# A new order of the same operations on all five engines of a two-block transformer kernel

### Which function is being tuned?

```python
xn = layernorm(x)                                # x: 16 x 512 x 256, f32
# block 1: state-space mixer and gated FFN
r = rmsnorm(xn) * norm1_w
z, xBC, dt_raw = split(r @ in_proj_w.T)          # 512, 512+32, 8 columns
xBC = silu(conv_b + depthwise_conv4(xBC))
u, B, C = split(xBC); B, C = B/(|B|+eps), C/(|C|+eps)
dt = softplus(dt_raw + dt_bias); A = exp(A_log)
for t in range(512):                             # state w, ys: 8 heads x 64 x 16
    S = 1 / (1 + dt[t]**2 * A)
    w = S * (w - dt[t]*A*ys + dt[t]*B[t]*u[t])
    ys = ys + dt[t] * w
    o[t] = ys @ C[t]
h = xn + ((o + D*u) * silu(z)) @ out_proj_w.T
hn = rmsnorm(h) * norm2_w
a = h + (silu(hn @ gate_w.T) * (hn @ up_w.T)) @ down_w.T      # 704 wide
# block 2: 64 small networks of 16 hidden units each, on xn
s = xn @ Win + bin_
g = einsum(relu(s[..., None]*W1 + b1), W2) + b2
f = g @ Wout + bout
out = x + a + f
```

### What does the change do?

No operation is added or taken out. The five lists of calls are permuted, within the bounds of what must come before what, and BANK_JOBS gives most products another bank and place. The `table(...)` calls, eight before and after, also stand in other places. The core of the diff:

```diff
@@ sync @@
+            load(small_loads, ev["load_small"])
             load(late_loads, ev["load_late"])
-            load(small_loads, ev["load_small"])
...
-            decays_by_head(0)
-            sources_by_head(0)
             outputs_by_head(0, 0)
             outputs_by_head(0, 1)
+            decays_by_head(0)
             outputs_by_head(0, 2)
             outputs_by_head(0, 3)
+            sources_by_head(0)
@@ gpsimd @@
+            gate(0, 0)
+            gate(0, 1)
             source_products(1)
             source_features(1)
-            gate(0, 0)
-            gate(0, 1)
+            state_sources(1)
             gate(0, 2)
-            state_sources(1)
@@ scalar @@
+            table("silu")
+            table("silu")
+            table("trig")
             high_parts(HEAD)
             inputs(0, 0)
             inputs(0, 1)
             high_parts(REST)
-            table("log")
             constants()
+            spreader()
             tap(0, "BC")
-            spreader()
+            silu_bc(0)
             softplus(0)
+            tap(0, "u1")
+            tap(0, "u0")
+            tap(0, "u2")
+            squares(0)
+            feature_inputs(0, 0)
+            gate_input(0, 0)
+            logarithms(0)
+            high_bc(0)
+            feature_inputs(0, 1)
+            gate_input(0, 3)
+            tap(0, "u3")
+            tanh(0)
+            gate_input(0, 2)
+            read_input(0)
+            feature_inputs(1, 1)
+            feature_inputs(1, 0)
+            arctan(0)
             gate_input(0, 1)
-            tap(0, "u0")
-            logarithms(0)
-            feature_inputs(0, 0)
+            inputs(1, 0)
+            split_s(0)
+            silu_u(0)
+            token_squares(0)
+            inputs(1, 1)
+            trig(0)
+            exponentials(0)
...
-            table("silu")
-            silu_bc(0)
...
+            tanh(1)
             table("silu")
...
+            exponentials(1)
             arctan(1)
...
+            table("log")
             gates(0, 0)
...
             normed_hidden(1, 1)
+            gates(1, 1)
+            table("exp")
+            gates(1, 3)
+            table("trig")
             gates(1, 0)
-            gates(1, 1)
             gates(1, 2)
-            gates(1, 3)
+            feature_sums(1)
             gates(1, 4)
             last_gate(1)
+            table("log")
@@ vector @@
             convolution(0, "BC")
+            row_statistics(1)
             steps(0)
-            row_statistics(1)
-            sums(0)
             normed_rows(1)
             convolution(0, "u0", "u1")
             low_bc(0)
+            sums(0)
+            convolution(0, "u2", "u3")
             angles(0)
...
+            source_weights(0)
             time_features(0, 2)
...
+            window(0, 0)
+            window(0, 1)
+            read_side(1)
@@ tensor @@
             project(0, "BC")
             project(0, "dt")
+            project(0, "u2")
+            project(0, "u1")
+            project(0, "u3")
+            project(0, "u0")
+            feature_rows(0, 1)
+            feature_rows(0, 0)
...
+            hidden_units(0, 0)
+            state_increments(0, 0)
...
+            window_outputs(0, 0)
+            window_outputs(0, 1)
...
+            gate_up(1, "v4")
+            ffn_out(0, 3)
             gate_up(1, "v3")
-            gate_up(1, "v4")
             gate_up(1, "gv")
-            ffn_out(0, 3)
             ffn_out(1, 0)
             ffn_out(1, 1)
+            ffn_out(1, 3)
             ffn_out(1, 2)
-            ffn_out(1, 3)
```

More of the change, by code:

```diff
@@ L392, in _ @@
             load_gate_up()
-            decays_by_head(0)
-            sources_by_head(0)
             outputs_by_head(0, 0)
             outputs_by_head(0, 1)
+            decays_by_head(0)
             outputs_by_head(0, 2)
             outputs_by_head(0, 3)
+            sources_by_head(0)
             load_x_again(0)
-            decays_by_head(1)
[L401 to L405, removed]
+            sources_by_head(1)
+            outputs_by_head(1, 1)
+            outputs_by_head(1, 3)
+            outputs_by_head(1, 2)
+            outputs_by_head(1, 0)
+            decays_by_head(1)
             load_x_again(1)
@@ L409, in _ @@
             store(1, 0, 1)
+            store(1, 3, 3)
             store(1, 2, 2)
-            store(1, 3, 3)
             eng.wait_ge(ev["stored"][0], 16 * 2)
@@ L544, in _ @@
             layer_norm(1)
+            output_differences(0)
             norms(0)
             source_differences(0)
-            output_differences(0)
             source_products(0)
@@ L551, in _ @@
             norms(1)
+            source_differences(1)
             output_differences(1)
-            source_differences(1)
             split_gate_up(0)
             split_gate_up(1)
+            gate(0, 0)
+            gate(0, 1)
             source_products(1)
             source_features(1)
-            gate(0, 0)
-            gate(0, 1)
+            state_sources(1)
             gate(0, 2)
-            state_sources(1)
             gate(0, 3)
@@ L564, in _ @@
             residuals(0)
-            output_bias(0)
             gate(1, 0)
             gate(1, 1)
+            output_bias(0)
             gate(1, 2)
@@ L808, in _ @@
[L808 to L835, removed]
-            table("silu")
[L837 to L850, removed]
-            arctan(1)
[L852 to L856, removed]
-            tokens(0, 2)
-            read_input(1)
+            tap(0, "u1")
[4 more added lines that the diff above has]
+            gate_input(0, 0)
@@ new lines, in _ @@
+            selector()
+            scale_gate_up(0)
+            tokens(0, 0)
+            tap(1, "BC")
+            state_exponentials(0)
+            silu_z(0)
+            tap(1, "u1")
+            gate_input(1, 2)
+            gate_input(1, 0)
+            tap(1, "u0")
+            softplus(1)
+            silu_bc(1)
+            source_by_step(0, 0)
+            squares(1)
+            gate_input(1, 3)
+            high_bc(1)
+            gate_input(1, 1)
+            token_squares(1)
+            split_s(1)
@@ new lines, in _ @@
+            logarithms(1)
+            tokens(0, 1)
+            source_by_step(0, 1)
+            read_input(1)
+            tap(1, "u3")
+            tap(1, "u2")
+            scale_gate_up(1)
+            gate_up_high_parts(0)
+            gate_up_high_parts(1)
+            tanh(1)
+            table("silu")
+            exponentials(1)
+            arctan(1)
+            tokens(0, 2)
+            hidden_units(0, 0)
+            source_by_step(0, 2)
+            hidden_units(0, 4)
+            tokens(0, 3)
@@ L859, in _ @@
+            hidden_units(0, 5)
+            hidden_units(0, 1)
             trig(1)
-            source_by_step(0, 2)
-            table("exp")
-            exponentials(1)
             state_exponentials(1)
[L864 to L870, removed]
             hidden_units(0, 6)
             hidden_units(0, 2)
+            silu_u(1)
@@ L873, in _ @@
             hidden_units(0, 3)
             hidden_units(0, 7)
+            hidden_units(1, 0)
             tokens(1, 0)
+            hidden_units(1, 4)
             tokens(1, 1)
             hidden_squares(0, 0)
-            feature_sums(0)
-            hidden_units(1, 4)
-            hidden_units(1, 0)
             source_by_step(1, 0)
             hidden_squares(0, 1)
+            hidden_units(1, 5)
             hidden_units(1, 1)
-            hidden_units(1, 5)
+            source_by_step(1, 1)
@@ L885, in _ @@
+            silu_z(1)
             hidden_units(1, 6)
@@ L887, in _ @@
             normed_hidden(0, 1)
-            source_by_step(1, 1)
-            tokens(1, 2)
-            silu_z(1)
+            table("log")
             gates(0, 0)
-            gates(0, 1)
+            tokens(1, 3)
             gates(0, 2)
             source_by_step(1, 2)
+            tokens(1, 2)
+            hidden_units(1, 2)
+            feature_sums(0)
+            gates(0, 1)
             gates(0, 3)
[L896 to L899, removed]
             gates(0, 4)
-            feature_sums(1)
             last_gate(0)
             hidden_squares(1, 0)
+            hidden_units(1, 3)
             hidden_squares(1, 1)
+            hidden_units(1, 7)
             normed_hidden(1, 0)
             normed_hidden(1, 1)
+            gates(1, 1)
+            table("exp")
+            gates(1, 3)
+            table("trig")
             gates(1, 0)
-            gates(1, 1)
             gates(1, 2)
-            gates(1, 3)
+            feature_sums(1)
             gates(1, 4)
             last_gate(1)
+            table("log")
         @block.vector
@@ L1170, in _ @@
             low_bc(0)
+            sums(0)
+            convolution(0, "u2", "u3")
             angles(0)
             token_norms(0)
-            split_s(0)
+            low_parts(1, 1)
             low_parts(1, 0)
-            low_parts(1, 1)
             read_side(0)
```

(250 more changed lines are left out.)

5 lines of the change are left out of this document (removed), and 42 rows, old and new, of the table BANK_JOBS.

### What did one profiled run look like?

The page is one execution under the profiler, slowest core; times in us unless marked ns, Lnnn a source line. Parts: engine busy times, 40 slices in busy tenths (PEclk is TensorE's granted clock), DMA queues, the critical chain, the costliest instruction groups (busy, mean ns, idle before and its releaser), DMA issues.

```text
span 200.3 us, 2998 instructions; the slowest of 8 cores (197.6 to 200.3 us)
## 1 busy us (share of the span) xinstructions
PE 178.6 (89%) x1050; PEld 132.4 (66%) x1050; DVE 125.7 (63%) x254; ACT 102.1 (51%) x170; POOL 84.5 (42%) x80
## 2 busy tenths in 40 slices
PE   4679969499749979798999999999999999999994
PEld 2247837377428966654666876786666888888883
DVE  1689999999999899999961564362404143222211
ACT  0497698996899983593927537202342112312000
POOL 6599597969004946195830237400202038000000
PEclk9999999999975799999999999999999999999999
DMA  5912670055691000304470003000000001000111
GB/s 116 269 24 82 201 257 3 2 171 132 102 232 21 2 0 6 104 0 80 91 188 13 0 3 106 3 0 0 3 0 0 0 0 52 0 5 0 52 52 52
DMA packets 19359, 12.15 MB, mean 61 GB/s; under 512 B 11216, under 2 KB 18192, under 8 KB 19344
## 3 DMA queue, kind: packets, MB, share of 16 engines
q1 hardware_dynamic: 19344, 11.96, 22.9%
HBM read 7.24 MB, written 1.05 MB: 41 GB/s over the span
## 4 chain that ended last, share of the span: by engine, by line
PE 53%; DVE 35%; issue 7%; DMA 2%; ACT 1%; POOL 1%; SPq 0%; DVEq 0%; POOLq 0%
DVE uz L1021 7%; PE ps_a L1452 5%; PE ps_t L1452 3%; PE ps_k L1452 3%; DMA rows<-x 2%; DVE V L1095 2%; PE ps_o L1358 2%; PE ps_a L1358 2%; DVE bc L1021 2%; PE ps_t L1278 2%; PE ps_t L1430 2%; PE ps_a L1430 2%; PE ps_k L1278 2%; PE ps_o L1430 2%; PE ps_k L1430 2%
## 5 line engine op out<-in xcount | busy, mean ns | idle before, releaser
L519 POOL TENSOR_TENSOR uz<-yw,uz 128x512 f32<-128x512 f32 x8 | 11.5, 1452 | 28.9 <-DVE yw L977 27.5
L1278 PE MATMUL ps_a<-xrh,w_hi 128*128 128x512 f32 (+1 forms) x28 | 11.6, 414 | 3.9 <-DVE bc L1021 3.1
L447 POOL TENSOR_SCALAR res<-rows,mv,row_scale 128x256 f32<-128x256 f32 x8 | 12.4, 1557 | 0.0
L1278 PE MATMUL ps_k<-xrh,w_hi 128*128 128x512 f32 x26 | 11.2, 429 | 0.7 <-DVE w_lo L926 0.7
L1279 PE MATMUL ps_a<-xrh,w_lo 128*128 128x512 f32 (+1 forms) x28 | 11.3, 403 | 0.0
L615 ACT ACTIVATE rows<-ps_k,b,w 128x512 f32<-128x512 f32 x9 | 6.8, 771 | 8.6 <-PE ps_o L1358 6.0
L743 ACT ACT_TABLE_LOAD x8 | 10.3, 1283 | 0.1
L1279 PE MATMUL ps_k<-xrh,w_lo 128*128 128x512 f32 x26 | 10.3, 394 | 0.0
L1114 DVE TENSOR_TENSOR tf_all<-X,tf_all 128x512 f32<-128x512 f32 (+3 forms) x16 | 10.1, 686 | 0.0
L1278 PE MATMUL ps_t<-xrh,w_hi 128*128 128x512 f32 x24 | 9.9, 411 | 0.0
L1279 PE MATMUL ps_t<-xrh,w_lo 128*128 128x512 f32 x24 | 9.5, 396 | 0.0
(11 more groups left out here) (289 smaller groups left out, 520.9 us busy)
## 6 DMA issues: line engine op xcount, KB each, us to landing
rows<-wgu_t SPq DMA_DIRECT2D x1, 1408.0 KB, 7.2
rows<-x SPq DMA_DIRECT2D x4, 256.0 KB, 3.3
TFK<-wi_t SPq DMA_DIRECT2D x1, 1024.0 KB, 7.7
SFK<-SF SPq DMA_DIRECT2D x16, 64.0 KB, 2.1
TFK<-tf_all SPq DMA_DIRECT2D x4, 256.0 KB, 3.5
rows<-x SPq DMA_DIRECT2D x2, 512.0 KB, 4.1
wd<-wd_t SPq DMA_DIRECT2D x1, 768.0 KB, 6.8
TFK<-tf_all SPq DMA_DIRECT2D x4, 192.0 KB, 3.8
```

The costliest lines, as they stand in the source:

```text
L447: ins = nc.gpsimd.tensor_scalar(res[b][:, t], xt[:, t], mv[b][:, t, 0:1], rstd[b][:, t:t + 1], ALU.subtract, ALU.mult)
L519: pool_tt(zs[b][:, :, at], yw[:, w % 2], zs[b][:, :, at], ALU.mult).then_inc(ev["yg_done"][b], 1)
L1278: mm(ps[rows_out, :], w_hi[:, k, at], xrh[:, k], start=(k == 0), stop=False)
```

### How long did it take before?

| | us |
|---|---|
| median of 3 runs | 202.78 (202.37 to 220.92) |
| the profiled execution's own time | 202.17 |
| its span, slowest core | 200.3 (all cores 197.6 to 200.3) |
| TensorE matmul busy | 178.6 (89%) |
| VectorE busy | 125.7 (63%) |
| ScalarE busy | 102.1 (51%) |
| GpSimd busy | 84.5 (42%) |

### What did the forecast say?

The prediction took VectorE to bound the kernel up to about 93 us and TensorE after, with ScalarE's table loads deciding the change: 202.8 + 3 + 3 + 1 - 2 = 207.8 us, predicted as 208, range 198 to 218 us.

### Did it help?

Change in run time: +6.4%.

| | before | new order |
|---|---|---|
| median of 4 runs | 203.46 us | 216.10 us (215.38 to 216.71) |
| ratio of the times | | 1.0639, 95% interval 1.0566 to 1.0713 |
| profiled execution, its own time | 202.17 us | 216.23 us |
| its span, slowest core | 200.3 us | 214.5 us (all cores 211.0 to 214.5) |
| span, median of the cores | 199.3 us | 212.8 us |

The two medians of the new order are over the 32 cores of its four runs. Those before are of 26 cores of eight executions, of the trace and of the runs beside the experiments.

The account below looks back on a forecast made before the run.

Parts of the forecast that it names:

- two regimes: Whole kernel: VectorE almost never idle up to about 93 us while TensorE has gaps; from there TensorE always busy.
- the number of loads and the engine: ScalarE's list: some 15 to 20 more table loads, at least 8 in the first 100 us, about 10 us more ScalarE.
- the price of each batch's delay: Softplus and angle scan: batch 0's step sizes near 23 us, scan about 37.5; net loss about 3 us for each batch.
- moved work fills TensorE's gaps: TensorE's early gaps: hidden units and window outputs of batch 0 that move ahead fill them, 2 us back.
- the last gate's eviction: End of the kernel: this eviction no longer hides behind an output product, 1 us lost.

### Why the forecast had the direction right and the size too small

**The cause.** The new order is slower mainly because ScalarE's list changes function, and so table, far more often in the first half, on an engine for which TensorE now waits: 22 table loads of 1.283 us in the first 115 us instead of 9 (29 in all instead of 9). With only the written loads moved in the new order, 13 loads fewer, the core span, at the median, fell from 212.8 to 206.3 us; with ScalarE's list also regrouped in three places it fell to 203.6; the old kernel has 199.3. So changes of ScalarE's list alone took back 9.2 of 13.5 us. Loads put into the old order, 11 of them in the first 105 us, cost 6.1 us. TensorE's own list has a part in how these delays show, for it now asks earlier for results of ScalarE. It was never put back, so how much that alone would have given is not shown.

**Right: two regimes.** It was said that the kernel is bound by VectorE up to about 93 us and by TensorE from there, and that the order gains or loses mainly in the first part. For TensorE the last 100 us are the same in both traces (97.25 and 96.33 us busy), and the first 100.3 us have become 114.5.

**Right: the number of loads and the engine.** 15 to 20 more loads had been counted in the new list, with 8 or more of them in the first 100 us. It was 20 more, 10 of them in the first 100 us (19 instead of 9), 12.8 us of ScalarE where about 10 had been expected. ScalarE was 75% busy there before, not 77% as was read. Taking 13 of the loads out again is what gave most back.

**The step that failed: the price of each batch's delay.** The forecast took 3 us for each batch, 6 us of losses in a net sum of 5. For batch 0 the step sizes came at 24.59 us (forecast 23, before 18.26) and the angle scan at 39.32 us (forecast 37.5, before 32.34). That is close. But the chain was not followed past the scan. TensorE's list now has the token transposes of batch 0, which need a Silu block of 1.91 us and its load, ahead of the first projection of batch 1; TensorE waited 4.18 us for them. Behind the same Silu block stood the copy of batch 0's token norms, then GpSimd's power and VectorE's reciprocal, for which TensorE waited 1.34 us more. The projection began at 48.29 us instead of 40.49, 7.8 us later, not 3. On another core (38.49 us before, 47.56 in the new order) moving the written loads brought it to 45.07 us, and regrouping ScalarE's list to 43.58. For batch 1 the angle scan came at 96.92 us instead of 74.20. Of these 22.7 us a part is a choice of the order, for other work stands ahead of it. But the softplus and the Silu behind it, with three loads in a row, and tanh, exponentials and arctan, with four loads between 83.75 and 91.73 us, held up copies for which TensorE waited 4.29 and 4.64 us. The in-order list of ScalarE was priced by the steps of its own chain, and not by the blocks and small copies in it that TensorE waits for.

**Not borne out: moved work fills TensorE's gaps.** It was said that hidden units and window outputs moved ahead would give 2 us back. TensorE's idle time rose instead, from 21.7 us (200.3 - 178.6) to 25.9 (214.5 - 188.6), with three waits for ScalarE of 4.2 to 4.6 us. No run moved this work back alone, so its own worth is not shown.

**Missing from the sum: TensorE's clock.** In and behind the long gaps the granted clock was 0.5, and the mean over a core fell from 0.97 to 0.944. With idle products put into four gaps of the new order the clock was 0.976 and the span 210.8 us, 2 us less; the one core that stayed at 1.000 took 207.2 us. In one of the gaps the idle products delayed real work on some cores, so these figures, 2 and 5.6 us, are estimates and not bounds. The clock is a smaller term, which the forecast did not have at all. By the Trainium skill, "TensorE: Matmul & The Clock Gate", section "HAM oscillation — how this bites in real kernels", waits between bursts of matmuls make the next burst start at the slow clock; the trace agrees, with a clock of 0.63 over 40 to 50 us around a gap of 4.18 us.

**Not seen: the last gate's eviction.** 1 us was added because no output product hides it any more. TensorE went from the last gate product at 200.72 us straight into the output product at 201.19 us: that product begins with rows of earlier gates, and they cover the eviction. The term was zero. The useless loads among those gates, 187.8 to 195.0 us, cost at most the 0.35 us that TensorE waited for a gate there.

So the sum had 3 + 3 + 1 - 2 = 5 us, and 13.5 us were measured by the spans. The last 4.3 us, between the regrouped kernel and the old one, are open. They follow the clock across the cores of one kernel, but filling that kernel's remaining long gap raised the clock to 0.967 and left the span at 203.3 us. The first candidate is that gap's cause: TensorE's list has the token transposes of batch 0 ahead of the projections of batch 1, and waits 4.25 us for them there. No run moved them back.

### What carries over to other kernels?

When a list of ScalarE is reordered, count the changes of table in it before anything else, then ask for every block and small copy behind a changed place which engine waits for it, and whether that engine's own list now asks earlier. What a load costs hangs on where it stands: 43% of the time of 11 early loads put into the old order showed, 6.5 us went with six early loads (7.7 us) taken out of the new one, and seven late ones cost at most 0.35 us. A written load ahead of a group such as Abs, Exp, Ln is part of the order; moved away from its group it costs its own time and lets the compiler put in more. Idle products in a gap of TensorE keep its clock up, but they have to fit the gap by a measured price at the clock that they will find, and they do not repair the wait itself.

### What did the runs show of the hardware?

- A table load took 1.283 us as the mean of a group in either trace (8 loads before, 7 in the new order), and in the softplus of batch 1 the next activation began 0.01 to 0.02 us after its end (load 62.47 to 63.75, Exp at 63.76). By the Trainium skill, "ScalarE: Activation LUTs", section "What ACT_TABLE_LOAD costs", a change of table costs about 1.28 us for the load and about 1.38 us for a drain. The load agrees. The drain is not to be seen here: Abs ended at 62.45 us, the load began at 62.47, and Abs, load and Exp follow each other without a hole.
- The compiler put separate loads before Exp and before Ln of one softplus, at 62.47 and 64.41 us in the new order. With a load of the table with both written ahead of the group, at 58.31 us in the kernel with only the written loads moved, that one was enough for the whole group.
- An f32 product of 128 by 128 with 128 columns from the identity took 0.23 us at full clock, as two instructions (36 products, 72 instructions, 8.20 us); the four transposes of `uz` behind them, one instruction each, took 0.60 us together.
- The span of one kernel followed the clock of its core: for the new order by 74 us for a whole unit of mean clock (32 cores, correlation -0.81), so 0.01 of clock was 0.7 us. This is no constant: with ScalarE's loads moved and its list regrouped it was 136 us (28 cores, correlation -0.88).
